# A per-pixel head with its first residue on GpSimd, and a reordered passage between the two weight stages

## What was changed

In the head, x comes in four DMAs and not in two; the transfer of bo moves from ScalarE's queue ahead of everything to SyncE's queue behind the first eight units of weights. The normalised x is stored pixel by pixel (channels innermost) by VectorE in 11 groups and ScalarE in 5, where it was 8 and 8 and stored by channel; the mean and centring then read it contiguously. All four high parts of the first tile are made in ScalarE's gaps of the head, and the first low part is computed by GpSimd.
Between the stages, the last spectra come two sub-steps earlier (after sub-step 3 of the first Wv tile), and the last way back comes after sub-step 0 of the second Wv tile, not after sub-step 3. The square of the sum moves to ScalarE; the square root there and the reciprocal on VectorE become a logarithm and an exponential on ScalarE with one correction step on VectorE as before. The first d needs no product of its own (d_of(0) was zero), so that `norm(0)` is one operation. Low parts and the bias of v are put where VectorE waited, and two high parts of Wo where ScalarE waited.

```diff
         @block.sync
-            for h in range(2):
-                sp.dma_start(xt[:, h * FEAT // 2:(h + 1) * FEAT // 2], ...).then_inc(x_in[h], 16)
+            for h in range(4):
+                sp.dma_start(xt[:, h * FEAT // 4:(h + 1) * FEAT // 4], ...).then_inc(x_in[h], 16)
             sp.dma_start(const[:, :], start_const).then_inc(const_in, 16)
             qk(0)
+            sp.dma_start(bo_row, bo.partition_broadcast(128)).then_inc(bo_in, 16)
         @block.gpsimd
+            pool.wait_ge(hi_done, 1)
+            nc.gpsimd.tensor_tensor(w_lo[:, 0, :], ring[:, 0, :], w_hi[:, 0, :].bitcast(f32), ALU.subtract).then_inc(lo_done, 1)
         @block.scalar
-            act.dma_start(bo_row, bo.partition_broadcast(128)).then_inc(bo_in, 16)
-            deviations(GN_VAR, GN_STEPS)
-            for g in range(1, G0, 2):
-                last = s_.activation(group_at(xc, g), group_at(xt, g), ACT.Identity,
+            deviations(GN_VAR, GN_STEPS, between=lambda: high((0, 0), 0))
+            for g in ACT_GROUPS:                     # range(2, G0, 3)
+                last = s_.activation(pixel_group(xc, g), channels(group_at(xt, g)), ACT.Identity,
-            high((0, 0), 0)
+            high((0, 0), 1)
             ...                                      # the squares of xn
-            high((0, 0), 1)
+            high((0, 0), 2)
             ...                                      # the root of ln_var
+            high((0, 0), 3)
             ...
                 high(v_tile(1), g)
-                if g == 2:
+                if g == 1:
                     q_spectrum(DIM - 1)
-                    act.wait_ge(col_turned, 2 * DIM)
-                    v_out(0, subs_before(v_tile(1)))
                     squares(DIM - 2)
             squares(DIM - 1)
-            act.wait_ge(dve_step, DVE_VAR)
-            s_.activation(prod_im[:, :], sum_sq[:, :], ACT.Sqrt).then_inc(act_step, 1)
+            act.wait_ge(sum_ready, 1)
+            s_.activation(col_k[:, :], sum_y[:, :], ACT.Square).then_inc(act_step, 1)
+            act.wait_ge(col_turned, 2 * DIM)
+            v_out(0, subs_before(v_tile(1)))
+            act.wait_ge(dve_step, LN_END + 2)
+            s_.activation(col_k[:, :], sum_sq[:, :], ACT.Ln).then_inc(ln_taken, 1)
+            act.wait_ge(ln_taken, 1)
+            s_.activation(col_k[:, :], col_k[:, :], ACT.Exp, scale=-0.5).then_inc(act_step, 1)
+            high(o_tile(0), 0)
             scale_ln(0)
+            high(o_tile(0), 1)
             o_high(0, 0)
         @block.vector
-            for g in range(0, G0, 2):
-                last = normalise(xc, xt, g)
+            for g in range(G0):
+                if g not in ACT_GROUPS:
+                    last = normalise(xc, xt, g)      # now written by pixel
-            step(v.tensor_reduce(ln_mean, of_channel(xc), AX.X, ALU.add))
+            step(v.tensor_reduce(ln_mean, pixel(xc), AX.X, ALU.add))
-                v.tensor_tensor(pixel(xn)[:, pix], of_channel(xc)[:, pix], of_pixel(ln_mean)[:, pix], ALU.subtract
+                v.tensor_tensor(pixel(xn)[:, pix], pixel(xc)[:, pix], of_pixel(ln_mean)[:, pix], ALU.subtract
             ...
-            k_col(last)
+                if g == 2:                           # inside the low parts of V_FIRST
+                    k_col(last)
             ...
-            for g in range(UNITS):
+            for g in range(UNITS - 1):
                 low(v_tile(1), g)
                 if g == 1:
                     centre(last - 1)
                     add_y(last - 1)
-                if g == 2:
                     product_re(last)
                     product_im(last)
                     add_sq(last - 1)
             centre(last)
-            add_y(last)
-            mean_and_variance()
-            deviation()
-            norm(0)
-            times_v(0)
+            v.tensor_tensor(sum_y[:, :], sum_y[:, :], d_of(last), ALU.add).then_inc(sum_ready, 1)
+            mean_and_variance()                      # square of the sum from ScalarE
+            low(v_tile(1), 3)
+            v_with_bias(0)
+            deviation()                              # no reciprocal
+            norm_first()                             # -sum_y * sum_sq
+            low(o_tile(0), 0)
+            times_v(0, with_v=False)
             o_low(0)
         @block.tensor
-                blocks(V_FIRST, u, patch(Q_ACC), u == 5 and (lambda: tiled_waits(DIM, True)))
-                if u == 2:
+                blocks(V_FIRST, u, patch(Q_ACC), u == 3 and (lambda: tiled_waits(DIM, True)))
+                if u == 1:
                     turn(2 * DIM - 1)
-                if u == 5:
+                if u == 3:
                     tiled(DIM, True)
-                blocks(v_tile(1), u, patch(K_ACC), u == 3 and (lambda: back_waits(DIM - 1)))
-                if u == 3:
+                blocks(v_tile(1), u, patch(K_ACC), u == 0 and (lambda: back_waits(DIM - 1)))
+                if u == 0:
                     back(DIM - 1)
```

More of the change, by code:

```diff
@@ L189, in program @@
         group_at = lambda a, g: a[:, CG * PIX * g:CG * PIX * (g + 1)]
+        channels = lambda a: a.rearrange("p (c s) -> p c s", c=CG)
+        pixel_group = lambda a, g: a.rearrange("p (s c) -> p c s", c=C)[:, CG * g:CG * g + CG]
+        ACT_GROUPS = range(2, G0, 3)
         MAC = AB * C * C
@@ L238, in program @@
         arrived = [sem(f"arrived{i}") for i in range(SLOTS)]
-        x_in = [sem(f"x_in{i}") for i in range(2)]
+        x_in = [sem(f"x_in{i}") for i in range(4)]
         const_in, small_in, bo_in = sem("const_in"), sem("small_in"), sem("bo_in")
@@ L247, in program @@
         bn_ready = sem("bn_ready")
-        gn_ready, resid_ready = sem("gn_ready"), sem("resid_ready")
+        gn_ready, resid_ready, sum_ready = sem("gn_ready"), sem("resid_ready"), sem("sum_ready")
+        ln_taken = sem("ln_taken")
         row_ready, col_turned, col_ready = sem("row_ready"), sem("col_turned"), sem("col_ready")
@@ L264, in program @@
         LN_VAR, LN_END = GN_STEPS + 4, GN_STEPS + 9
-        DVE_VAR = LN_END + 3
-        GN2 = DVE_VAR + 6
-        ACT_LN, ACT_LN2 = 2, 3
+        DVE_LN2 = 7
+        GN2 = LN_END + DVE_LN2
+        ACT_LN, ACT_LN2 = 2, 4
         K_PART = MAC // (DIM - K_AT)
@@ L299, in qk @@
                 tile_rows((d, 1), Wk, d)
-            for h in range(2):
-                sp.dma_start(xt[:, h * FEAT // 2:(h + 1) * FEAT // 2], x[:, h * FEAT // 2:(h + 1) * FEAT // 2]).then_inc(x_in[h], 16)
+            for h in range(4):
+                sp.dma_start(xt[:, h * FEAT // 4:(h + 1) * FEAT // 4], x[:, h * FEAT // 4:(h + 1) * FEAT // 4]).then_inc(x_in[h], 16)
             sp.dma_start(const[:, :], start_const).then_inc(const_in, 16)
             qk(0)
+            sp.dma_start(bo_row, bo.partition_broadcast(128)).then_inc(bo_in, 16)
             qk(1)
@@ L311, in _ @@
                 tile_rows(o_tile(d - 1), Wo, d - 1)
-            sp.wait_ge(ln_centred, 2 * MAC // M)
+            sp.wait_ge(ln_centred, 2 * MAC // M - 1)
             sp.dma_start(k_both[0:PIX], modes).then_inc(k_in, 16)
@@ L317, in _ @@
                 tile_rows(o_tile(d - 1), Wo, d - 1)
-            sp.wait_ge(ln_centred, DIM)
+            sp.wait_ge(ln_centred, DIM - 1)
             sp.dma_start(endc, end_const).then_inc(end_in, 16)
@@ L356, in high, with deviations @@
                 s_.activation(w_hi[:, g, :], ring[:, slot, :], ACT.Copy).then_inc(hi_done, 1)
-            def deviations(var_step, done):
+            def deviations(var_step, done, between=None):
                 act.wait_ge(dve_step, var_step)
                 s_.activation(g_inv, g_var, ACT.Sqrt).then_inc(act_step, 1)
+                if between:
+                    between()
                 act.wait_ge(dve_step, done)
-            deviations(GN_VAR, GN_STEPS)
-            for g in range(1, G0, 2):
-                last = s_.activation(group_at(xc, g), group_at(xt, g), ACT.Identity,
+            deviations(GN_VAR, GN_STEPS, between=lambda: high((0, 0), 0))
+            for g in ACT_GROUPS:
+                last = s_.activation(pixel_group(xc, g), channels(group_at(xt, g)), ACT.Identity,
                                      scale=g_inv[:, g:g + 1], bias=g_shift[:, g:g + 1])
             last.then_inc(gn_ready, 1)
-            high((0, 0), 0)
+            high((0, 0), 1)
             for g in range(4):
@@ L422, in qk @@
                 for g in range(UNITS):
-                    if before or g >= 2:
+                    if before:
                         high((d, 0), g)
@@ L471, in _, with o_part @@
                 high(v_tile(1), g)
-                if g == 2:
+                if g == 1:
                     q_spectrum(DIM - 1)
-                    act.wait_ge(col_turned, 2 * DIM)
-                    v_out(0, subs_before(v_tile(1)))
                     squares(DIM - 2)
             squares(DIM - 1)
-            act.wait_ge(dve_step, DVE_VAR)
-            s_.activation(prod_im[:, :], sum_sq[:, :], ACT.Sqrt).then_inc(act_step, 1)
```

(64 more changed lines are left out.)

## The program it belongs to

```python
# x: (2, 64, 64, 32) f32; P = 8, HEADS = 8, DIM = 32
def _L0_conv_ref(x, ...):
    xn = _ln(x, ln1_scale, ln1_bias)
    q, k, v = (_proj_heads(xn, W, b) for W, b in ((Wq, bq), (Wk, bk), (Wv, bv)))   # 8x8 patch convolutions
    out = jnp.fft.irfft2(jnp.fft.rfft2(_x_to_patch(q)) * jnp.fft.rfft2(_x_to_patch(k)), s=(P, P))
    out = _ln(_patch_to_x(out), ln2_scale, ln2_bias)          # over DIM
    o = (v * out).transpose(0, 2, 3, 1, 4).reshape(B, H, W, HEADS * DIM)
    return _patch_conv(o, Wo, bo) + x                         # back to pixels
def _L1_conv_ref(x, kernel, conv_w, conv_b):
    x_low = jnp.fft.rfftn(x, axes=(1, 2))[:, :16, :16, :]
    x_filt = jnp.fft.irfftn(pad(jnp.einsum('bijc,coij->bijo', x_low, kernel)), axes=(1, 2))
    return jax.nn.gelu(x_filt + jnp.einsum('bhwc,co->bhwo', x, conv_w) + conv_b)
x = x + _L0_conv_ref(_gn(x), ...)     # _gn: group norm, 16 groups
x = x + _L1_conv_ref(_gn(x), ...)
```

## The kernel as it stood

| what | value |
|---|---|
| median of three runs | 1640.57 us |
| the profiled execution | 1638.67 us, span 1636.9 us |
| TensorE / VectorE / ScalarE / GpSimd busy | 96% / 90% / 76% / 1% |
| DMA share in the windows from 1160 to 1260 us | 0.95 to 0.97, with TensorE busy 20.00 of each 20.00 us |
| first block of the weights starts (L936) | 37.51 us |
| four products of 128x512 on VectorE, contiguous (L614) | 2.50 us together |
| end of the last way back between the stages (L987) | about 852.6 us |
| one block product of 128x512 at granted clock 1.00 | 0.39 us, one started every 0.23 us |

### Its profile

The page is one execution under the profiler, slowest core; times in us unless marked ns, Lnnn a source line. Parts: engine busy times, 40 slices in busy tenths (PEclk is TensorE's granted clock), DMA queues, the critical chain, the costliest instruction groups (busy, mean ns, idle before and its releaser), DMA issues.

```text
span 1636.9 us, 22912 instructions
## 1 busy us (share of the span) xinstructions
PE 1578.9 (96%) x7934; PEld 1281.8 (78%) x7934; DVE 1470.9 (90%) x1078; ACT 1240.2 (76%) x950; POOL 19.0 (1%) x26
## 2 busy tenths in 40 slices
PE   2999999999999999999997999999999999999988
PEld 1778778787787787787775888888888888888777
DVE  6898898898898988988988999999999999999876
ACT  4978878878888888788766777787777777877731
POOL 0000000000000000000000000000000000000021
PEclk9999999999999999999998999999999999999979
DMA  6888898898898988988986999999999999999710
GB/s 268 336 342 333 331 349 333 330 346 332 332 353 326 343 338 330 350 333 330 346 321 239 376 376 378 376 374 381 379 376 375 378 375 364 421 398 374 297 41 26
DMA packets 75265, 544.44 MB, mean 333 GB/s; under 512 B 8368, under 2 KB 8624, under 8 KB 9392
## 3 DMA queue, kind: packets, MB, share of 16 engines
q1 hardware_dynamic: 74960, 542.94, 86.1%
q10 hardware_dynamic: 288, 1.28, 0.2%
HBM read 543.14 MB, written 1.05 MB: 332 GB/s over the span
## 4 chain that ended last, share of the span: by engine, by line
PE 91%; DVE 3%; ACT 2%; DMA 1%; issue 1%; POOL 0%; POOLq 0%; SPq 0%; DVEq 0%; ACTq 0%
PE bank L936 28%; PE bank L940 27%; PE bank L937 27%; PE bank L987 2%; PE bank L966 2%; PE bank L958 2%; ACT w_hi L356 1%; PE bank L1114 1%; DMA arena<-in_L_conv_Wv 1%; DVE w_lo L632 1%; PE bank L1027 1%; DMA store<-in_x 1%; PE bank L1069 0%; PE bank L1077 0%; PE bank L1148 0%
## 5 line engine op out<-in xcount | busy, mean ns | idle before, releaser
L632 DVE TENSOR_TENSOR w_lo<-arena,w_hi 128x2048 fp32r<-128x2048 f32 x512 | 1153.1, 2286 | 120.3 <-ACT w_hi L356 117.8
L356 ACT ACTIVATE w_hi<-arena 128x2048 fp32r<-128x2048 f32 x512 | 964.6, 1914 | 141.4 <-PE bank L940 134.4
L936 PE MATMUL bank<-w_hi,x_hi 128*128 128x512 f32 x1536 | 609.0, 396 | 2.2 <-DVE x_lo L619 2.0
L940 PE MATMUL bank<-w_hi,x_lo 128*128 128x512 f32 x1536 | 598.9, 390 | 0.7 <-DVE col_k L639 0.7
L937 PE MATMUL bank<-w_lo,x_hi 128*128 128x512 f32 x1536 | 598.7, 390 | 0.0
L936 PEld LDWEIGHTS bank<-w_hi,x_hi 128*128 128x128 f32 x1536 | 288.4, 188 | 73.7 <-DVE w_lo L632 12.6
L940 PEld LDWEIGHTS bank<-w_hi,x_lo 128*128 128x128 f32 x1536 | 288.3, 188 | 63.1 <-DVE col_k L639 1.1
L937 PEld LDWEIGHTS bank<-w_lo,x_hi 128*128 128x128 f32 x1536 | 288.7, 188 | 57.0
L936 PE MATMUL bank<-w_hi,o_hi 128*128 128x512 f32 x512 | 204.8, 400 | 14.5 <-DVE w_lo L632 14.5
L940 PE MATMUL bank<-w_hi,o_lo 128*128 128x512 f32 x512 | 201.2, 393 | 0.0
L937 PE MATMUL bank<-w_lo,o_hi 128*128 128x512 f32 x512 | 200.9, 392 | 0.0
(11 more groups left out here) (141 smaller groups left out, 713.4 us busy)
## 6 DMA issues: line engine op xcount, KB each, us to landing
arena<-in_L_conv_Wq SPq DMA_DIRECT2D x128, 1024.0 KB, 4.8
arena<-in_L_conv_Wk SPq DMA_DIRECT2D x128, 1024.0 KB, 4.8
arena<-in_L_conv_Wv SPq DMA_DIRECT2D x128, 1024.0 KB, 4.8
arena<-in_L_conv_Wo SPq DMA_DIRECT2D x128, 1024.0 KB, 4.8
store<-in_L_conv_kernel SPq DMA_DIRECT2D x1, 2048.0 KB, 15.1
store<-in_end_const SPq DMA_DIRECT2D x1, 1572.5 KB, 6.9
store<-in_x SPq DMA_DIRECT2D x2, 512.0 KB, 7.1
store<-in_L_conv_bo ACTq DMA_DIRECT2D x1, 1024.0 KB, 9.2
```

Source lines behind the costliest of these rows:

```text
L356: s_.activation(w_hi[:, g, :], ring[:, slot, :], ACT.Copy).then_inc(hi_done, 1)
L632: v.tensor_tensor(w_lo[:, slot, :], ring[:, slot, :], w_hi[:, g, :].bitcast(f32), ALU.subtract).then_inc(lo_done, 1)
L936: t_.matmul(acc, a_hi, hi, start=start, stop=False)
L940: last = t_.matmul(acc, a_lo, hi, start=False, stop=stop)
```

## On the chip

New time over old: 0.9913, so faster.

The changed kernel takes 1625.98 us (median of four, 1624.45 to 1626.17) against 1640.14 us beside it: 14.2 us less, a ratio of 0.9913 with a 95% interval of 0.9899 to 0.9927. The two profiled executions lie 12.5 us apart (1638.67 and 1626.17 us, spans 1636.9 and 1624.4): that of before is the lowest of its runs and that of after the highest of its own.

What follows compares the result with a forecast made beforehand. TensorE is busy without a gap in the long stages, so time comes only from the head and the wait between stages: 5.9 + 9 = 15 us of 1640.6, predicting 1625.5 us, range 1619 to 1633.

Steps and rivals of the forecast that it cites:

- The wait between the stages: Between the stages: TensorE's standstill of 9.46 us shrinks to some 2.5 us, so 7 us less.
- The logarithm, the exponential and their tables: Between the stages: replacing the root and the 3.29 us reciprocal, they give back 2 to 3 us.
- The slow clock behind the wait: After the wait between the stages: ten products at 0.63 us where 0.39 is usual; its removal saves 2 us.
- The head: Up to TensorE's first weight block at 37.51 us: earlier inputs, contiguous reduction and centring, and the moved low part save 5.9 us.
- x and the constants are there sooner: Head: without bo and with x in quarters, x and the constants are in 2 us sooner.
- the reduction: Head: the reduction over channels, 3.60 us by stride, becomes contiguous at 2.50 us and saves 1.1 us.
- the centring: Head: the centring, 3.81 us, becomes contiguous at 2.50 us and saves 1.3 us.
- the first low part: Head: VectorE's 2.28 us before the first residue of x goes to GpSimd; with ready high parts, 1.5 us saved.
- GpSimd's low part lies off the path: Head: GpSimd needs at most 5.1 us, starts near 14 us and is needed only after 34 us.
- a way to lose: GpSimd slows VectorE in the head and the earlier way back only moves the wait: 1642 us; slower given 0.02.

## Review

### Why the prediction was right in its total, and wrong in its parts

The kernel became 14.2 us faster (1640.14 to 1625.98 us), where 1625.5 was forecast. The main cause is the passage between the q/k and the V/O stage: its chain of work was shortened and moved earlier. TensorE's wait before the first Wo block fell from 9.46 to 1.16 us, and the Wo products behind it no longer run at half clock. With the passage alone changed the kernel took 1629.53 us, 10.5 us under the kernel before beside it, and the trace puts 10.3 of the 12.5 us between the two spans there.

- *The wait between the stages, 7 us less.* Right in kind, 1.3 us too small: 8.3 us. The forecast left 2.5 us of waiting and 1.16 stayed. Three parts carry it, each shown by taking it back alone and measuring the passage between the same two points of TensorE's program: with the last way back after sub-step 3 of the second Wv tile again it is 5.6 us longer, with the first high and low parts of Wo made after o 3.9 us, with the square root and the reciprocal 5.7 us (waits and slow products together). The square moved to ScalarE and the shorter first norm were not taken back alone; what they give is not shown.
- *The logarithm, the exponential and their tables give back 2 to 3 us.* This term missed. There are two table loads of 1.28 us, and from the first load to the end of the exponential 3.87 us pass, about as long as the 0.63 and 3.29 us of the root and the reciprocal. But they run on ScalarE, while VectorE makes a low part of 2.29 us and adds a bias, so that they give back almost nothing: with the root and the reciprocal put back, VectorE's correction step starts 2.9 us later against TensorE's work, and TensorE's wait is 2.9 us longer.
- *The slow clock behind the wait, 2 us.* Right: 1.95 us, from the distance between the first Wo block and the next turn, a transposition by TensorE (6.18 us before, 4.23 after). Of the ten slow products eight took 0.63 us, the first 0.77 and the last 0.52.
- *The head, 5.9 us.* This is the step that failed: 2.3 us, 1.69 at the first weight block. Its terms: the normalising starts 1.94 us sooner, as x and the constants are there sooner (2 forecast; at 14.65 us, and at 13.67 to 14.59 in the five runs of other kernels with the same work up to there; no run separates the four DMAs of x from the moved bo), the reduction 1.3 (1.1), the centring 1.3 (1.3), the first low part 1.1 (1.5). Together they give 5.7 us. Against them stands a loss of 4.0 us in the normalising stretch, 3.21 us before and 7.21 after.
- *GpSimd's low part lies off the path.* This is the assumption behind it, and it is wrong. Its duration was well bounded (4.54 us, at most 5.1 forecast) and nobody waits for its result, but while it ran, one VectorE operation of 128 elements, 0.27 us in its row of eleven, lasted 4.61 us. With the low part back on VectorE the kernel took 1622.84 us, and the first block started at 32.55 us and not at 35.82. With GpSimd's start put off until x is normalised it took 1624.20 us. The forecast named this risk as a way to lose and gave it nothing in the sum. The trace of the kernel before had a sign of it: in the last stage two small VectorE operations took 0.64 and 0.65 us beside GpSimd's, where the same two take 0.18 and 0.17 in the head.

That the total came within 0.5 us is luck: the errors ran against each other, with 3.6 us too much in the head, 1.3 us too little between the stages, and 1.7 us by which the medians lie further apart than the two profiled spans. Of these last, 1.5 us are there because the profiled execution of the kernel before was its fastest.

### What to carry to other kernels

An operation moved to GpSimd is not free because its result is needed late: look at what VectorE issues while it runs, and put it where VectorE reduces or takes one of its inputs from PSUM. When one long wait sits between two stages, list the whole chain that ends it and take work that depends on nothing in it (the next weight's parts) into its gaps; moving a slow function to another engine pays by what it then overlaps, even with two table loads. And price the slow clock behind a wait together with the wait: taking 2.9 us of waiting back lengthened the passage by 5.7.

### What the runs showed of the hardware

- Whether VectorE is held up by a GpSimd instruction depends on the kind of VectorE's operation. A `TENSOR_SCALAR` in SBUF lasted until GpSimd's `TENSOR_TENSOR` was over (4.61 us for 0.27, and 2.28 us for 0.19 when GpSimd's work was moved); a `TENSOR_REDUCE` was not held up (2.28 us with and without GpSimd). The trace of the kernel before adds two kinds, first from its head and then from its last stage:

```profile
15.54 0.18 DVE L546 TENSOR_TENSOR stat<-stat 128x16 f32<-128x16 f32 x1
...
1584.94 0.68 DVE L798 TENSOR_TENSOR resid<-bank,store 128x512 f32<-128x512 f32 x1
1584.98 0.72 POOL L336 TENSOR_TENSOR arena<-arena,resid 128x256 f32<-128x256 f32 x1
...
1585.70 0.72 POOL L335 TENSOR_TENSOR arena<-arena,resid 128x256 f32<-128x256 f32 x1
...
1585.81 0.64 DVE L546 TENSOR_TENSOR stat<-stat 128x16 f32<-128x16 f32 x1
```

  A `TENSOR_TENSOR` with both inputs in SBUF (L546) was held until GpSimd's ended (1586.45 and 1586.42 us), 0.64 us for 0.18; one that takes an input from PSUM (`bank`, L798) took its usual 0.68 us.
- Elements written one pixel (128 bytes) apart cost VectorE nothing: eleven operations in 2.98 us against eight contiguous ones in 2.14. Reading by channel did cost: 3.60 us against 2.28 for the reduction of the same 2048 elements.
- The logarithm followed by the exponential loaded two tables here, 1.28 us each. The Trainium skill, "ScalarE: Activation LUTs", section "What ACT_TABLE_LOAD costs", gives 1283 ns for a load, and the trace agrees. It adds about 1380 ns of drain to each; here the logarithm starts 0.01 us after its load ends, and the exponential's load 0.02 us after the logarithm, so the measurement decides: 1.3 us a load. The last stage needs the square root again, and so there is a third load that the kernel before did not have (at 1566.31 us); ScalarE's next work there begins at 1571.87, and nothing waits for the load.
- A wait of 1.16 us left the granted clock at 1.00 (2.4 GHz). After 3.48 us of waiting it was 0.85 for 0.6 us and then 0.50 (1.2 GHz) for 3 us; after 4.05 us of waiting the next 5.7 us ran at 0.50, after 9.46 us the next 4. A wait of 2.03 us, with waits of 1.71 and 0.92 in the 12 us before it, was followed by 0.87 for 1.1 us and 0.50 for 3 us. At the head the first products can take 0.63 to 0.80 us, while the clock recorded for that stretch is 1.00; this differed between kernels with the same head (0.50 and 0.79 us for the first product), and what decides it is open.
